# Placing the edges, counting the sources and projecting the first layer's nodes in one stage

**Profile.** One profiled execution on the slowest core, in us unless ns is written; L12 is line 12 of the kernel. 1 busy time (PEld: TensorE's weight loads), 2 busy tenths in 40 slices (PEclk: granted clock), 3 DMA queues, 4 the chain that ended last, 5 costly groups with the idle time before them and its releaser, 6 DMA issues. The chain is left out here.

```text
span 9697.2 us, 104387 instructions
## 1 busy us (share of the span) xinstructions
PE 5647.0 (58%) x22765; PEld 4344.9 (45%) x22765; DVE 5316.3 (55%) x14840; ACT 3093.6 (32%) x9163; POOL 4960.2 (51%) x5076
## 2 busy tenths in 40 slices
PE   1332663581554567676666533967777755555496
PEld 1332443471443544344444433966666643223385
DVE  8664667683886521212222434467777756777332
ACT  1001882110000223233233254426666622333121
POOL 0775771565772047667477376105554425776201
PEclk9998775785776766677777655987778876555698
DMA  1221661452551035445455311026666634554254
GB/s 59 52 51 49 160 161 40 146 164 70 160 156 58 9 110 158 150 143 158 135 157 158 89 13 19 13 74 197 186 186 189 184 108 115 136 135 124 96 185 144
DMA packets 754712, 1138.54 MB, mean 117 GB/s; under 512 B 179239, under 2 KB 569050, under 8 KB 753850
## 3 DMA queue, kind: packets, MB, share of 16 engines
q0 software_dynamic: 245568, 612.79, 24.3%
q1 hardware_dynamic: 508666, 520.67, 16.8%
HBM read 798.04 MB, written 334.92 MB: 117 GB/s over the span
## 5 line engine op out<-in xcount | busy, mean ns | idle before, releaser
L635 POOL DMA_INDIRECT G<-l_mixed,src_main x1326 | 1255.9, 947 | 778.6 <-POOLq L68 375.4
L658 PE MATMUL psum<-weighed,ident 128*128 128x256 f32 x2652 | 1107.2, 560 | 533.7 <-ACT weighed L647 530.8
L771 PE MATMUL psum<-weighed,ident 128*128 128x260 f32 (+2 forms) x2380 | 849.9, 515 | 767.7 <-DVE state L836 342.8
L986 PE MATMUL psum_s<-weighed,ident 128*128 128x258 f32 (+1 forms) x2652 | 990.7, 529 | 437.2 <-ACT weighed L938 435.4
L658 PEld LDWEIGHTS psum<-weighed,ident 128*128 128x128 f32 x2652 | 646.5, 268 | 982.7 <-ACT weighed L647 893.8
L771 PEld LDWEIGHTS psum<-weighed,ident 128*128 128x128 f32 x2380 | 605.9, 289 | 1011.4 <-issue 391.4
L680 DVE SCALAR_TENSOR_TENSOR state<-state,cont_main,psum 128x256 f32<-128x256 f32 x660 | 316.9, 480 | 1318.5 <-PE psum L658 1318.5
L903 POOL DMA_INDIRECT G<-l_left,src_main x884 | 854.7, 967 | 269.4 <-issue 269.4
L739 POOL DMA_INDIRECT G<-l_source,src_main x884 | 839.9, 950 | 280.1 <-issue 241.3
L986 PEld LDWEIGHTS psum_s<-weighed,ident 128*128 128x128 f32 x2652 | 660.3, 267 | 701.6 <-ACT weighed L938 593.6
L647 ACT ACTIVATE weighed<-G,weight_main 128x256 f32<-128x256 f32 x1326 | 601.0, 500 | 1092.5 <-DMA G<-l_mixed,src_main 1092.5
(11 more groups left out here) (435 smaller groups left out, 11763.7 us busy)
## 6 DMA issues: line engine op xcount, KB each, us to landing
run<-state SPq DMA_DIRECT2D x663, 128.0 KB
run<-state SPq DMA_DIRECT2D x442, 129.0 KB
w1s<-in_L_ffn_w SPq DMA_DIRECT2D x32, 1024.0 KB, 7.7
w2s<-in_L_ffn_w SPq DMA_DIRECT2D x32, 1024.0 KB, 5.9
run<-state SPq DMA_DIRECT2D x221, 132.0 KB
run<-state SPq DMA_DIRECT2D x221, 130.0 KB
run<-state SPq DMA_DIRECT2D x221, 128.5 KB
rows_i<-in_dst_rows SPq DMA_DIRECT2D x56, 448.0 KB
```

Of the source, the lines that this page charges most:

```text
L635: pool.indirect_dma_start(out=G[:, r % RING, k, :], out_offset=None, in_=e.source, in_offset=bass.IndirectOffsetOnAxis(ap=g.src[:, r * K + ...
L658: last = pe.matmul(psum[:, r % WR, 0:F], C.ident[:], weighed[:, r % WR, k, :], start=(k == 0), stop=(k == K - 1))
L771: last = pe.matmul(psum[:, r % PB, 0:W], C.ident[:], weighed[:, r % WR, k, :], start=(k == 0), stop=(k == K - 1))
L986: last = pe.matmul(psum_s[:, r % 2, part, 0:w], C.ident[:], weighed[:, r % WR, k, part * w:(part + 1) * w], start=(k == 0), stop=(k == K - 1))
```

**Old kernel.**

| | before |
|---|---|
| median of three runs | 9703.84 us (9700.28 to 9706.45) |
| the profiled execution's own time | 9698.95 us |
| span of its profile | 9697.2 us |
| counting loop | 23.3 to 184.6 us |
| prefix sums and norms of the degrees | 185.6 to 233.9 us |
| the edges' 392 scatters | 247.2 to 772.1 us |
| the self-loops' 25 scatters | 772.4 to 803.6 us |
| reading the records, to its last VectorE operation | to 826.7 us |
| norm and transposes: first VectorE operation | 827.6 us |
| projection: its 25 scatters | 876.3 to 918.3 us |
| first VectorE operation of the edge pass | 922.5 us |

**Task.**

```python
def _layernorm(x, axis=-1, eps=1e-05):
    m = jnp.mean(x, axis=axis, keepdims=True)
    v = jnp.var(x, axis=axis, keepdims=True)
    return (x - m) / jnp.sqrt(v + eps)
...
    src = jax.random.randint(jax.random.fold_in(_gk, 2), (50000,), 0, 3125, jnp.int32)
    dst = jax.random.randint(jax.random.fold_in(_gk, 3), (50000,), 0, 3125, jnp.int32)
...
    def _L0_gnn_ref(h, W, att, src, dst):
...
        z = jnp.einsum('nd,hdf->nhf', h, W)
        a_src, a_dst = (att[:, :F], att[:, F:])
        es = jnp.einsum('nhf,hf->nh', z, a_src)
        ed = jnp.einsum('nhf,hf->nh', z, a_dst)
        e = jax.nn.leaky_relu(es[src] + ed[dst], SLOPE)
        e = jnp.where(e == 0.0, NEG, e)
        m = jax.ops.segment_max(e, dst, num_segments=N)
        m = jnp.where(jnp.isfinite(m), m, 0.0)
        ex = jnp.exp(e - m[dst])
        denom = jax.ops.segment_sum(ex, dst, num_segments=N)
        safe = jnp.where(denom[dst] > 0.0, denom[dst], 1.0)
        alpha = ex / safe
        out = jax.ops.segment_sum(alpha[:, :, None] * z[src], dst, num_segments=N)
        return out.reshape(N, H * F)
```

**Change tried.** The sources' one-hots, their matmuls and the adding up leave the counting loop. A new function, `place_and_project`, places the edges in 49 groups of eight tiles and, in the steps between them, counts the sources (28 batches of 14 tiles) and does the norm, the transposes, the projection and the scores of the 25 node tiles. The records have three buffers instead of two, and the loops over groups are written out. Only the main graph's sort uses it. The calls of `turn` and `project` ahead of the first edge pass are gone; both functions stay for other layers. `Edges` now keeps `src_hi` and `src_lo`, and `norm_out` is computed at the end of the new stage.

In the counting loop (VectorE, then TensorE):

```diff
                     with v.Fori(0, TURNS) as i:
                         for s in range(2):
                             hold(v, counted[s], i + 1, v_passed)
-                            for k, (_, hi, lo) in enumerate(both):
-                                at = bass.ds(i * (2 * SUB) + s * SUB, SUB)
-                                v.tensor_tensor(oh_hi[:, s, k], wide(C.iota_row[:], 1, SUB),
-                                                wide(hi[:, at], 2, P), ALU.is_equal)
-                                last = v.tensor_tensor(oh_lo[:, s, k], wide(C.iota_row[:, 0:NT], 1, SUB),
-                                                       wide(lo[:, at], 2, NT), ALU.is_equal)
-                            last.then_inc(hot_ready[s], 1)
-                        for s in range(2 if g.degrees else 0):
-                            v.drain()
-                            v.wait_ge(counted[s], i + 2)
-                            v.tensor_tensor(out_count[:], out_count[:], psum[:, s, 1, 0:SUB * NT],
-                                            ALU.add).then_inc(added[s], 1)
+                            at = bass.ds(i * (2 * SUB) + s * SUB, SUB)
+                            v.tensor_tensor(oh_hi[:, s], wide(C.iota_row[:], 1, SUB),
+                                            wide(dst_hi[:, at], 2, P), ALU.is_equal)
+                            v.tensor_tensor(oh_lo[:, s], wide(C.iota_row[:, 0:NT], 1, SUB),
+                                            wide(dst_lo[:, at], 2, NT), ALU.is_equal).then_inc(hot_ready[s], 1)
 
...
                             hold(pe, taken[s], i + 1, pe_passed)
-                            if g.degrees:
-                                hold(pe, added[s], i + 1, pe_passed)
-                            for k in range(len(both)):
-                                for j in range(SUB):
-                                    last = pe.matmul(psum[:, s, k, j * NT:(j + 1) * NT], oh_hi[:, s, k, j],
-                                                     oh_lo[:, s, k, j], start=True, stop=True)
+                            for j in range(SUB):
+                                last = pe.matmul(psum[:, s, j * NT:(j + 1) * NT], oh_hi[:, s, j], oh_lo[:, s, j],
+                                                 start=True, stop=True)
                             last.then_inc(counted[s], 1)
```

The new function (of it GpSimd, TensorE, ScalarE and VectorE; SyncE loads the rows, weights and zeros and stores the tables group by group when `out_ready` says so):

```diff
+def place_and_project(nc, C, g, edges, dst_rows, weight, att_rows, att, source, target, ends_table):
 
     T = g.T
-    offset, dst_i, src_i, w_f = edges.offset, edges.dst_i, edges.src_i, edges.w_f
-    dst_f, dst_lo, loop_slot = edges.dst_f, edges.dst_lo, edges.loop_slot
-    SUB = max(s for s in range(1, 9) if T % (2 * s) == 0)
-    TURNS = T // (2 * SUB)
+    SUB = max(n for n in range(1, 9) if T % n == 0)
+    GROUPS = T // SUB
+    RR = 3
+    BATCH = max(n for n in range(1, 512 // NT + 1) if T % n == 0)
+    BATCHES = T // BATCH
+    H, W = 4, D + 4
+    APPLY = NT + 1
+    STEPS = max(GROUPS + 1, APPLY + NT + 3, 2 * BATCHES + 1)
...
+        spot = ph.sb("spot", [P, RR, SUB], I32)
+        rec = ph.sb("rec", [P, RR, SUB, 4], I32)
...
             @block.gpsimd
             def _(pool):
+                for i in range(GROUPS):
+                    pool.wait_ge(rec_ready, i + 1)
+                    for j in range(SUB):
+                        pool.indirect_dma_start(
+                            out=g.records, out_offset=bass.IndirectOffsetOnAxis(ap=spot[:, i % RR, j:j + 1], axis=0),
+                            in_=rec[:, i % RR, j, :], in_offset=None).then_inc(rec_sent[i % RR], 16)
                 pool.wait_ge(loops_ready, 1)
                 for t in range(NT):
                     pool.indirect_dma_start(
+                        out=g.records, out_offset=bass.IndirectOffsetOnAxis(ap=edges.loop_slot[:, t:t + 1], axis=0),
                         in_=loop_rec[:, t, :], in_offset=None).then_inc(loops_sent, 16)
+                pool.wait_ge(zero_sent, 16)
+                for t in range(NT):
+                    if t % GRP == 0:
+                        pool.wait_ge(out_ready, t // GRP + 1)
+                    pool.indirect_dma_start(
+                        out=ends_table, out_offset=bass.IndirectOffsetOnAxis(ap=g.end_row[:, t:t + 1], axis=0),
+                        in_=out[:, t, W:W + H], in_offset=None).then_inc(ends_sent, 16)
+                pool.wait_ge(ends_sent, 16 * NT)
                 pool.wait_ge(loops_sent, 16 * NT)
+                for j in range(RR):
+                    pool.wait_ge(rec_sent[j], 16 * SUB * ((GROUPS - j + RR - 1) // RR))
+
+            @block.tensor
+            def _(pe):
+                def look_up(i):
+                    pe.wait_ge(hot_ready, i + 1)
+                    if i:
+                        pe.wait_ge(lookup_read, i)
+                    for j in range(SUB):
+                        last = pe.matmul(psum_l[:, j * NT:(j + 1) * NT], hot_t[:, j * P:(j + 1) * P],
+                                         edges.offset[:, i * SUB + j, :], start=True, stop=True)
+                    last.then_inc(looked_up, 1)
+
+                def count_sources(b):
+                    pe.wait_ge(from_ready, b + 1)
+                    if b:
+                        pe.wait_ge(count_added, b)
+                    for j in range(BATCH):
+                        last = pe.matmul(psum_c[:, j * NT:(j + 1) * NT], from_hi[:, j], from_lo[:, j],
+                                         start=True, stop=True)
+                    last.then_inc(counted, 1)
+
+                def turn_tile(t):
+                    pe.wait_ge(normed_ready, t + 1)
+                    if t >= 2:
+                        pe.wait_ge(x_ready, t - 1)
+                    for k in range(DC):
+                        last = pe.transpose(psum_t[:, t % 2, k * P:(k + 1) * P], normed[:, t % 2, k * P:(k + 1) * P],
+                                            C.ident[:])
+                    last.then_inc(turned, 1)
+
+                def project_tile(t):
+                    if t == 0:
+                        pe.wait_ge(loaded, loads)
+                    pe.wait_ge(x_ready, t + 1)
+                    if t >= 2:
+                        pe.wait_ge(out_copied, t - 1)
+                    for k in range(DC):
+                        last = pe.matmul(psum_p[:, t % 2, 0:D], x[:, t % 2, k, :], w[:, k, :],
+                                         start=(k == 0), stop=(k == DC - 1))
+                    last.then_inc(projected, 1)
+
+                for i in range(STEPS):
+                    if 0 <= i - 1 < GROUPS:
+                        look_up(i - 1)
+                    if i % 2 == 1 and i // 2 < BATCHES:
+                        count_sources(i // 2)
+                    if 0 <= i - APPLY - 1 < NT:
+                        turn_tile(i - APPLY - 1)
+                    if 0 <= i - APPLY - 2 < NT:
+                        project_tile(i - APPLY - 2)
+
+            @block.scalar
+            def _(act):
+                act.wait_ge(have_var, 1)
+                act.activation(spread[:], spread[:], ACT.Sqrt).then_inc(rooted, 1)
+                for t in range(NT):
+                    act.wait_ge(turned, t + 1)
+                    if t >= 2:
+                        act.wait_ge(projected, t - 1)
+                    act.activation(x[:, t % 2], psum_t[:, t % 2, 0:D].rearrange("p (k q) -> p k q", q=P),
+                                   ACT.Copy).then_inc(x_ready, 1)
+                act.wait_ge(out_clipped, 1)
+                act.activation(norm[:], norm[:], ACT.Sqrt).then_inc(out_rooted, 1)
+
+            @block.vector
+            def _(v):
+                v.memset(zeros[:], 0.0).then_inc(zero_made, 1)
+                v.memset(rec[:], 1)
+                v.memset(loop_rec[:], 0)
+                v.memset(out_count[:], 0.0)
+                v.drain()
+                v.memset(loop_rec[:, :, 2], 2)
+                v.tensor_copy(loop_rec[:, :, 0], C.node_i[:])
+                v.tensor_copy(loop_rec[:, :, 3], C.node_i[:])
+                v.drain()
+                v.sem_inc(loops_ready, 1)
+
+                def mark_edges(i):
+                    v.wait_ge(rows_in[i % 2], 16 * (i // 2 + 1))
+                    if i:
+                        v.wait_ge(looked_up, i)
+                    v.tensor_scalar(hi_i[:], rows_i[:, i % 2], P - 1, None, ALU.bitwise_and)
+                    v.tensor_copy(rows_f[:], rows_i[:, i % 2]).then_inc(rows_used, 1)
+                    v.drain()
+                    v.tensor_scalar(hot_t[:], hi_i[:], C.iota_col[:, 0:1], None, ALU.is_equal).then_inc(hot_ready, 1)
+                    v.tensor_tensor(oh_lo[:, i % 2], wide(C.iota_row[:, 0:NT], 1, SUB),
+                                    wide(edges.dst_lo[:, i * SUB:(i + 1) * SUB], 2, NT), ALU.is_equal)
+                    for j in range(SUB):
+                        v.scalar_tensor_tensor(junk[:], rows_f[:, j * P:(j + 1) * P],
+                                               edges.dst_f[:, i * SUB + j:i * SUB + j + 1], C.below[:],
```

(209 more changed lines are left out.)

58 lines of the change are left out of this document (21 added, 37 removed).

**Estimate beforehand.** The prediction took VectorE to bound the counting loop and GpSimd the placing loop. Its terms, -87 - 93 + 32 + 55 = -93 us, gave 9611 us, range 9575 to 9650.

**Effect.** The edit saved 1.4% of the run time.

| | before | after |
|---|---|---|
| median | 9705.15 us (9700.28 to 9709.96, 4 runs) | 9570.67 us (9566.50 to 9579.28, 4 runs) |
| ratio | | 0.9863, 95% interval 0.9846 to 0.9880 |
| span of the profile | 9697.2 us | 9577.6 us |
| counting loop on VectorE | 23.3 to 184.6 us | 23.5 to 89.9 us |
| first VectorE operation of the placing stage | 234.8 us | 140.3 us |

A forecast was written before the change was run, and what follows sets the result against it.

The forecast's parts named there:

- GpSimd stays the limit of the placing stage: Placing loop: GpSimd needs about 11.7 us per group of eight tiles, VectorE 10 to 11.5, so GpSimd limits narrowly.
- The strongest way to the slow side: Placing loop: VectorE needs 15 us per group, 735 us instead of 525, about 9766 us; slower by over 0.2%: chance 0.02.
- The scatters grow longer: Placing loop: scatters delayed 36 to 50 us by sources' one-hots, about 12 by scoring products and norm; together 55 us.
- What leaves the counting loop: Counting loop: sources' one-hots and adding of counts go, 56.5, 14.4 and 14.6 us, with small waits about 87 us.
- The separate norm and projection taken out: Between reading the records and the edge pass: separate norm, transposes and projection go, about 93 us with one barrier kept.
- the 25 scatters of the target ends added: After the loops' scatters on GpSimd: 25 target-end scatters join the path, 1.26 us each, 32 us.
- The third buffer of records brings almost nothing: Placing loop: a third buffer of records gains almost nothing, since GpSimd hardly waited for records.
- the four terms: Whole change: -87 counting loop, -93 separate stages, +32 target-end scatters, +55 longer placing scatters; sum -93 us.

**Why the forecast had the right sign and fell short by 41 us.**

**The main cause.** In the kernel before, three pieces of work stood one after the other ahead of the first edge pass, each in a stage with its own limit: one-hots of the sources on VectorE, the placing's scatters on GpSimd, and the norm, transposes and projection, with VectorE busy for 60.5 of 95.8 us. The change puts the first and the third beside the scatters, where GpSimd is the limit and VectorE had time to spare. With the projection alone moved into the placing stage the kernel took 9639.41 us, 70.9 less than before; the sources' counting moved as well brought another 68.7 us. The account from the two traces, by the borders of the stages:

| | change, us |
|---|---|
| start of the counting loop, 23.3 to 23.5 us | +0.2 |
| counting loop, 161.3 to 66.4 us | -94.9 |
| prefix sums between the counting loop and the placing stage | +0.2 |
| start of the placing stage to its first scatter, 12.4 to 15.2 us | +2.9 |
| the edges' scatters, 524.9 to 548.4 us | +23.5 |
| the target ends' scatters, now after the self-loops' (735.5 to 767.1 us) | +31.5 |
| last scatter to the end of the reading stage, 23.1 to 22.0 us | -1.1 |
| from there to the edge pass, 95.8 to 0.7 us | -95.1 |
| sum: the edge pass begins earlier by | -132.8 |

**The forecast that GpSimd stays the limit of the placing stage: right.** It worked without a wait for records from its first scatter to its last, while VectorE waited 32.1 us for buffers. Measured per group of eight tiles: 548.4 / 49 = 11.2 us, where 11.7 was forecast.

**The strongest way to the slow side, VectorE as the limit at 15 us per group: didn't come.** With the sources' work left out of the placing stage VectorE waited 75.9 us instead of 32.1, and GpSimd's gaps stayed at 118.9 us.

**The scatters grow longer: right in the mechanism, wrong in the size.** This is the step that failed: the term of +55 us. The forecast took it that a scatter that begins beside a VectorE operation with two operands in SBUF waits for that operation's end, and added 55 us to the edges' scatters, some 43 of them for the sources' one-hots and 12 for the scores and the norm. The waiting was there, but the stretch of scatters grew by 23.5 us only. Four things lie in the difference.

First, the one-hots: 29.7 us instead of 43. I matched every scatter that took longer than 0.98 us with the VectorE operation that ended some 0.84 us before it. 27 scatters end late behind a pair of the sources' comparisons, by 1.10 us each, where 1.3 to 1.8 was forecast. An estimate from the rows: a scatter that begins at any moment of the first comparison (2.03 us) or of the whole pair (about 2.5 us), one every 1.26 us, would lose 1.3 or 1.7 us. But the second comparison held up a scatter only once, and in ten of the 28 pairs a scatter had just begun, 0.04 or 0.05 us before the first, and ran through; the next then lost only 0.7 us. Leaving the sources out shortened the stretch of scatters by 28.4 us (kernel 9542.38 us), and giving their comparisons one operand in PSUM by 27.1 us (kernel 9540.25 us, against 9570.67), which bears out the 29.7.

Second, scores and norm: 6.6 us, not 12, since each of the ten products of the scores held up one scatter, by 0.64 us on average.

Third, something the forecast left out: the kernel before already lost 25.7 us in this way, to masks, conversions and small copies between SBUF tiles, and of that only 17.7 us are left, with 49 groups instead of 56 and without the copy of the targets for each group. That is 8.0 us back.

Fourth, GpSimd's gaps between the scatters were 4.7 us longer before: three of 1.8 to 2.1 us are gone. Together 29.7 + 6.6 - 8.0 - 4.7 = 23.6.

The Trainium skill, page "SBUF — State Buffer", section "Who interferes with whom", says that a VectorE instruction with two SBUF inputs contends with a GpSimd instruction that reads SBUF, and that one with at most one SBUF input, outside the two-port modes, doesn't. By that rule the scatters, which read their slots from SBUF, are held up by the one-hots as first written and not with an operand in PSUM: the traces agree, with 2.23 us against 0.95 for a scatter that begins 0.62 us into a one-hot. The same section infers, from an older measurement, that such an operation doesn't hold up the writing of descriptors. This kernel's scatters are held up, and there the measurement decides; whether they wait for the reading of the slots or for the writing of descriptors, no run here shows.

**What leaves the counting loop: -87 us forecast, -94.9 measured.** The row of the adding up in the trace before showed 14.6 us of work and 12.3 us of idle time ahead of it, and the forecast put in only "small waits" of about 1.5 us in place of the 12.3. In the loop before, the adding waited for the matmuls of the same turn, and VectorE had nothing else to run meanwhile. A loop of nothing but pairs of comparisons takes 2.37 us each, 28 times: 66.4 us. With the 12.3 us in full the forecast would have been 97.8, some 3 us too much: two comparisons in a row overlap by about 0.08 us in the traces, so that 28 pairs take less than the 71 us of their rows.

**The separate norm and projection taken out, and the 25 scatters of the target ends added: right.** From the end of the reading stage to the edge pass 95.1 us went, where 93 were forecast, and the scatters of the target ends cost 31.5 us, where 32 were forecast.

**The third buffer of records brings almost nothing: right, by one run.** With two buffers the stretch of scatters was 4.3 us longer, and the one run took 9580.5 us, against 9566.5 to 9579.28 for the changed kernel.

**The sum.** The errors of size nearly all went the same way: 31 us for the scatters, 8 for the counting loop, 2 for the removed stages, 1 for reading the records, less 3 for the later first scatter. The range reached down only 36 us below the forecast and so missed the time by 4 us. With the one-hots at the low end of their own estimate (36 us, and 12 for the rest) and the idle time of the counting loop in full, the sum would have been -98 - 93 + 32 + 48 = -111. That the sign and three of the four terms came out near isn't luck; each can be found in the traces.

**What to carry to other kernels.**

When stages with different limits stand one after the other, price a merger by the limiting engine alone: what the other engines take on is free as long as they still wait for it, and only what it takes from the limiting engine counts. Count also what already holds the limiting engine up in the kernel before: part of that can go. Read the idle column beside the busy one when a loop loses its work; the wait goes as well. Where GpSimd issues indirect DMAs back to back, look at every VectorE operation beside it that reads two SBUF operands, and put one of them in PSUM if there is a bank free: here two changed operands and one copy were worth 27 us of scatters, and the kernel took 30 us less.

**What the hardware showed.**

A scatter issued by GpSimd that begins while a VectorE tensor_tensor of two SBUF operands runs ends 0.82 to 0.85 us after that operation, as late as 2.66 us after its own start, and one that began 0.05 us before the operation isn't held up at all (0.96 us). Nor was VectorE's operation longer then (2.03 us). Of the operations with one SBUF operand, the 1.49 us reductions of the scores held up none, though a scatter began 1.06 us into each of the ten (0.96 us); masks, conversions and comparisons of 1024 integers in SBUF (0.70 to 0.76 us each) did, by some 0.2 us a time. The adding of counts from PSUM (513 ns, 28 times) tells nothing here, since no scatter began during one. Reading a broadcast row of 128 float32 numbers from PSUM instead of SBUF left the comparison's time as it was: 2024 ns against 2025.
